# Expert columns of the slots: fetched one at a time, three slots ahead, instead of in batches of thirteen

**Profiler page.** The page is one execution under the profiler, slowest core; times in us unless marked ns, Lnnn a source line. Parts: engine busy times, 40 slices in busy tenths (PEclk is TensorE's granted clock), DMA queues, the critical chain, the costliest instruction groups (busy, mean ns, idle before and its releaser), DMA issues.

```text
span 357.0 us, 5950 instructions
## 1 busy us (share of the span) xinstructions
PE 254.3 (71%) x1474; PEld 191.7 (54%) x1474; DVE 239.0 (67%) x774; ACT 137.0 (38%) x279; POOL 168.5 (47%) x154
## 2 busy tenths in 40 slices
PE   0015686899989899898999985109899699799100
PEld 0005542647646475474866554108899599799000
DVE  1357547594987979879595257746688098578285
ACT  1002355467665656556576441003333133233000
POOL 3768546454668587653515041730355145435300
PEclk9999889899999999999999999557999699899755
DMA  7454158222212248120101044452345144432397
GB/s 213 68 103 132 16 142 240 47 30 32 30 18 72 29 101 255 15 76 0 60 0 46 15 133 163 142 140 51 109 137 135 47 124 103 132 91 87 94 340 279
DMA packets 30654, 36.13 MB, mean 101 GB/s; under 512 B 3999, under 2 KB 28321, under 8 KB 30369
## 3 DMA queue, kind: packets, MB, share of 16 engines
q1 hardware_dynamic: 17968, 18.94, 18.3%
q0 software_dynamic: 8016, 12.63, 15.0%
q10 hardware_dynamic: 4640, 4.21, 3.6%
HBM read 23.26 MB, written 13.42 MB: 103 GB/s over the span
## 4 chain that ended last, share of the span: by engine, by line
PE 32%; DVE 22%; DMA 14%; POOL 13%; issue 11%; ACT 4%; DVEq 1%; SPq 1%; POOLq 0%; ACTq 0%
PE ps L468 7%; POOL x_rows L444 6%; PE ps L533 6%; PE ps L470 6%; PE ps L469 6%; POOL h L357 4%; DMA raw<-y_rows 3%; DMA vz<-x_rows 3%; DMA h<-w_word,widx 3%; DMA h<-w_seg,sidx 3%; PE ps L681 2%; PE ps L702 2%; DVE h L1309 2%; DVE bn L951 1%; POOL qst L431 1%
## 5 line engine op out<-in xcount | busy, mean ns | idle before, releaser
L533 PE MATMUL ps<-prob,vz 128*128 128x512 f32 x128 | 64.5, 624 | 5.9 <-ACT prob L765 5.8
L450 POOL DMA_INDIRECT y_rows<-yd,to_row x39 | 38.2, 980 | 59.9 <-DVE yd L1298 50.9
L444 POOL DMA_INDIRECT x_rows<-rows,dest x32 | 35.3, 1102 | 29.6 <-DVE dest L1133 21.1
L743 ACT ACTIVATE xT_hi<-ps 128x256 fp32r<-128x256 f32 (+1 forms) x47 | 19.8, 421 | 76.3 <-PE ps L681 46.9
L533 PEld LDWEIGHTS ps<-prob,vz 128*128 128x128 f32 x128 | 23.4, 199 | 25.7 <-ACT prob L765 13.1
L765 ACT ACTIVATE prob<-ps 128x512 f32<-128x512 f32 x64 | 34.8, 598 | 3.6 <-PE ps L520 3.6
L518 PE MATMUL ps<-qT,kpad 128*128 128x512 f32 x64 | 31.9, 552 | 3.3 <-ACT kpad L743 2.3
L468 PE MATMUL ps<-w_hi,xT_hi 128*128 x78 | 26.8, 343 | 7.1 <-issue 5.4
L357 POOL DMA_INDIRECT h<-w_word,widx x16 | 25.5, 1594 | 9.0 <-DMA h<-w_pos 5.5
L357 POOL DMA_INDIRECT h<-w_seg,sidx x16 | 25.2, 1575 | 4.9 <-issue 2.8
L1277 DVE TENSOR_TENSOR y<-ps,prob 128x256 f32<-128x256 f32 x39 | 16.3, 418 | 16.6 <-issue 14.2
(11 more groups left out here) (141 smaller groups left out, 701.9 us busy)
## 6 DMA issues: line engine op xcount, KB each, us to landing
vz<-x_rows SPq DMA_DIRECT2D x39, 129.0 KB, 2.3
raw<-w SPq DMA_DIRECT2D x4, 1024.0 KB, 7.6
raw<-y_rows SPq DMA_DIRECT2D x16, 256.0 KB, 5.6
prob<-b SPq DMA_DIRECT2D x2, 1024.0 KB, 7.3
out<-h ACTq DMA_DIRECT2D x8, 256.0 KB, 5.3
h<-w_pos SPq DMA_DIRECT2D x3, 512.0 KB, 3.8
x_rows<-pad_rows ACTq DMA_DIRECT2D x1, 903.0 KB, 5.4
y_rows<-yd,to_row POOLq DMA_INDIRECT x39, 3.1
```

The lines of the kernel that those rows point to most:

```text
L444: nc.gpsimd.indirect_dma_start(out=x_rows, out_offset=bass.IndirectOffsetOnAxis(ap=dest[:, t, k:k + 1], axis=0), in_=rows[:, t % (2 * RBUF ...
L450: nc.gpsimd.indirect_dma_start(out=y_rows, out_offset=bass.IndirectOffsetOnAxis(ap=to_row[:, t:t + 1], axis=0), in_=slot_y[:, n, :], in_of ...
L533: ins = nc.tensor.matmul(bank(V_BANK), vz[:, p % 2, a, g * P:(g + 1) * P], prob[:, a, g, :], start=(g == 0), stop=(g == KVH - 1))
L743: nc.scalar.activation(out_ap, in_ap, ACT.Copy).then_inc(done, 1)
```

**Starting point.**

| | before |
|---|---|
| time, median of 3 (lowest to highest) | 355.15 us (354.84 to 357.3) |
| span of the profiled execution | 357.0 us |
| PE (TensorE) busy | 254.3 us, 71% |
| DVE (VectorE) busy | 239.0 us, 67% |
| ACT (ScalarE) busy | 137.0 us, 38% |
| POOL (GpSimd) busy | 168.5 us, 47% |
| chain that ended last | PE 32%, DVE 22%, DMA 14%, POOL 13%, issue 11% |

**Computes.**

```python
h = tok(x, mask)                                   # word + position + segment, layernorm
h = h + attn(layernorm(h))
xf = layernorm(h).reshape(2048, 256)
scores = xf @ W_gate + b_gate                      # 8 experts
topk_val, topk_idx = top_k(scores, 2)
hid = relu(xf @ W1[e] + b1[e])                     # 256 -> 256, for each chosen expert e
y   = hid @ W2[e] + b2[e]
h = h + sum over the two experts of topk_val * y
```

**Change tried.** The columns of slots 0 to 2 are loaded ahead of the loop. At the end of step `s` of the loop, on both engines, the column of slot `s+4` is loaded by itself; `column(s)` only looks up a value that is there. Six older values are kept instead of two. Nothing else is changed.

```diff
-LOADED = SLOTS // 3
+AHEAD = 3
...
-    def __call__(self, s):
-        if s not in self.values:
-            a, b = s, min(s + (LOADED if s else XBUF), SLOTS)
+    def fetch(self, a, b):
+        if a < SLOTS:
             _, values = self.nc.values_load_multi_w_load_instructions(
                 self.table[0:1, a:b], engines=[self.engine], min_val=0, max_val=self.max_val,
                 skip_runtime_bounds_check_because="the table is worked out within the bounds")
-            self.values = dict(zip(range(a, b), values)) | {k: v for k, v in self.values.items() if k > a - 3}
+            self.values = dict(zip(range(a, b), values)) | {k: v for k, v in self.values.items() if k > a - 6}
+
+    def __call__(self, s):
         return self.values[s]
...
             column = SlotValues(nc, slot_col, mybir.EngineType.PE, (EXPERTS - 1) * D)
+            column.fetch(0, AHEAD)
             for s in range(-2, SLOTS + 1):
...
                 if s >= 1:
                     down(s - 1, (s - 1) % 2, column(s - 1))
+                if s >= -1:
+                    column.fetch(s + 1 + AHEAD, s + 2 + AHEAD)
...
             column = SlotValues(nc, slot_col, mybir.EngineType.DVE, (EXPERTS - 1) * D)
+            column.fetch(0, AHEAD)
             for s in range(-2, SLOTS + 1):
...
                     V.tensor_tensor(slot_y[:, m % YBUF, :], ps[:, 6 + m % 2, 0:D], b2_f[:, bass.ds(column(m), D)],
                                     ALU.add).then_inc(slot_out_ready, 1)
+                if s >= -1:
+                    column.fetch(s + 1 + AHEAD, s + 2 + AHEAD)
```

**After the run.** The kernel now needs 2.6% less time.

| | before | after |
|---|---|---|
| time, median (lowest to highest) | 355.0 us (354.39 to 357.3), 4 runs | 347.19 us (346.41 to 347.9), 4 runs |
| ratio to before | | 0.9741, 95% interval 0.9708 to 0.9774 |
| span of the profiled execution | 357.0 us | 344.6 us |
| PE busy | 254.3 us, 71% | 249.5 us, 72% |
| DVE busy | 239.0 us, 67% | 240.6 us, 70% |

The kernel is faster by 7.8 us of median.

A forecast was written before the change was run, and what follows sets the result against it. The prediction took TensorE as the bound where the change acts, apart from the batch loads. Its sum was 355.15 - 13.5 - 0.5 + 3.6 = 344.8 us; it predicted 344.5 us, range 340.5 to 350.5 us.

The forecast's parts named there:

- That the batches lie on the path: At the batch loads: TensorE loads, multiplies, then VectorE loads; TensorE has no idle time in which to catch up.
- The size of the batches' cost: At the three batch loads: about 13.5 us lost, out of 14.2 us that VectorE's bias addition waited on issue.
- The ratio it names: At the worst batch, a step of 8.61 us instead of 1.83: 6.8 us of a 7.05 us wait were lost.
- The price of single loads: 36 added loads on each engine, 0.3 to 0.5 us each; 0.1 us a slot not hidden, 3.6 us.
- The first load out from behind the first product: At the first load: taking it from behind the first product saves about 0.5 us more.
- The strongest way to end slower: If TensorE's sequencer doesn't run ahead, 36 loads cost 18 us against 14 saved: about 359 us; slower by over 1% 0.05.

**Why the prediction was right, and which terms were off.**

I had forecast 344.5 us with a range of 340.5 to 350.5 us; the kernel takes 347.19 us instead of 355.0. The main cause of the gain is the one named: the loads of thirteen and nine expert columns into registers stood open on TensorE and VectorE, and the change removes them. A slot is 128 rows of one expert, and a step, the time from one slot to the next, is 1.85 us ordinarily. In a second trace of the kernel before, the three steps in which a batch was loaded took 11.45 us more than three ordinary steps; after the change there is no such step, and the wait of VectorE's bias addition on nothing but issue falls from 12.3 us in that trace to nothing.

**That the batches lie on the path, as a chain of TensorE's load, the product and VectorE's load: right.** With single loads on TensorE alone the excess of the batch steps fell from 11.45 to 5.8 us and the kernel took 0.9913 of the time before; with single loads on VectorE alone it fell to 8.2 us, and the ratio was 0.9846 (its ten runs scattered from 348.65 to 355.71 us). Each engine's batches cost something by themselves. That they came late was little of the harm: with batches of thirteen fetched three slots ahead on both engines the kernel took 353.65 us against 356.19, and at the second batch TensorE then stood idle for 3.00 us and had a mean granted clock of 0.64 in the 8 us around it.

**What the forecast left out of the chain: TensorE's clock.** It priced the step as it was measured, so the sum is not wrong by it, but it named only the loads. At the second batch of thirteen TensorE stood idle for 2.80 us, its granted clock was 0.50 behind that (its lower level, 1.2 GHz), and the product between the two loads took 1.66 us, about 1 us more than an ordinary one. With batches of twelve the loads were shorter and the granted clock stayed at 1.00 around all three batches.

**Why the batches were so dear: I had taken their length from the rows without asking for its reason.** One rule fits the loads of the slot loop: from a start at a multiple of four in the table, values are cheap in whole fours; from any other start each is paid for singly. Thirteen values from slot 4 took TensorE 1.13 us, thirteen from slot 17 took it 3.47 us. When the batches of the kernel before were made twelve long, so that they start at slots 4, 16 and 28, TensorE's later loads fell from 3.47 and 2.91 us to 1.25 and 1.57 us, and the kernel took 348.56 us against 356.33: 7.8 us from one number, with the batches still late and still behind the product. A repetition of the changed kernel in the same comparison gained 9.6 us, so that is four fifths of the gain. What single loads take away is, for the most part, the length of the later two batches. What hasn't been separated is the place in the table from the numbers of the registers that a batch is loaded into, which moved with it.

**The size of the batches' cost: 13.5 us forecast, 11.5 measured.** This is the term that made the forecast too low. (The ratio it names, 6.8 of 7.05 us applied to 14.2 us, gives 13.7 us, and the sum would be 344.6 instead of 344.8 us.) It was taken from one profiled execution whose span, 357.0 us, was long: the second trace spans 354.5 us, with waits of 12.3 instead of 14.2 us. In the other runs the time of a run lies 1.8 to 2.0 us above its span, so an execution with a span of 357.0 us would take at least 358.8 us, above each of the 36 times measured for the kernel before (354.39 to 357.96 us).

**The price of single loads: 0.1 us a slot allowed, 3.6 us in all; right in kind and nearly in size.** TensorE does 151 matmuls in 18.00 us after the change, 1.91 us a slot instead of 1.83; 0.08 us in 36 slots are 2.9 us. It is TensorE's alone: with single loads only on VectorE the slots kept 158 matmuls in 18.00 us, with single loads only on TensorE they had 151. VectorE's load, 0.30 to 0.32 us, is hidden behind its last addition. On TensorE the loads vary from 0.30 to 0.70 us, and the price goes with their length: in two traces of single loads the 22 under 0.33 us delayed the next product by 0.01 us on average, the 24 over 0.45 us by 0.12 us, and all together by 0.06 us of the 0.08 us a slot. Why they vary wasn't found. The run that was to double each load tested nothing, as its second load was dropped from the program.

**The first load out from behind the first product: 0.5 us forecast, gained there and not kept.** From the start of the first `xT_lo` (the low part of a slot's rows, made by VectorE) to the first bias addition it was 3.1 us in both traces of before and 2.5 us after. But from the first `xT_lo` to the sixth it was 8.8 and 9.4 us before, 9.3 us after and 9.9 us in the repetition, so nothing of it is left beyond the scatter.

**The strongest way to end slower, each single load fully open at 0.5 us, did not come about.** TensorE's sequencer runs ahead of its matmuls: a load of 0.30 us is covered all but whole (0.01 us on average), and one of over 0.45 us costs 0.12 us, not 0.5.

The sum by measured terms: 11.5 us saved, 2.9 us paid, less about 0.4 us, because a batch was followed by a step of 1.70 instead of 1.85 us, makes 8.2 us. The medians differ by 7.8 us in the first comparison and by 9.6 us in the repetition, and the stage of the experts is shorter by 8.3 and 7.7 us; what lies beyond that is outside the stage and was not looked into.

**What to carry to other kernels.**

Before a batch of register loads is moved or split, look at each load's own duration and at where in the table it starts: here thirteen values cost TensorE 1.13 us from slot 4 and 3.47 us from slot 17. Loads of one value, spread over the loop, are hidden by an engine with slack and cost a twentieth of a slot on one without; batches that start at multiples of four came within 1.4 to 1.8 us of that with one changed number. Count the clock into a stall: behind 2.80 us of idle TensorE's granted clock was 0.50. And take the size of a stall from two traces of the kernel before: one may be of a long execution.

**What the runs showed of the hardware that I had not expected.**

- A register load from SBUF: one value 0.30 us, four from slot 0 0.53 us on TensorE, twelve from slot 4 or 16 0.85 us on VectorE, thirteen from slot 4 1.12 to 1.37 us, eleven from slot 28 1.46 us, thirteen from slot 17 2.96 us, nine from slot 30 2.07 us. From a start at a multiple of four twelve values cost 0.07 us each, from slot 17 thirteen cost 0.23 us each. The Trainium skill, "Runtime: NRT & Kernel Launch", section "Instruction fetch mechanics", gives about 200 ns a register for such loads, in bulk too, and speaks of loads from HBM; the batches here that start at no multiple of four, from SBUF, are near that figure, and the others are three times as cheap.
- The same load isn't always as long. The thirteen values from slot 17 took VectorE 2.96 us in both traces of before, where TensorE loaded nothing beside it, and 3.21 and 3.53 us in two kernels where TensorE did; the nine from slot 30 took 2.07 us and then 2.68 and 2.41 us. Whether the neighbour is the reason wasn't tested.
- The load of slots 0 to 2 in the kernel after, at 231 us beside the last scatters of rows, took 2.32 us on TensorE and 2.01 us on VectorE, more than twelve values elsewhere. It cost nothing, as TensorE was waiting for its rows. Four values (slots 0 to 3) loaded at the same place, in the kernel with early batches, took only 1.15 and 1.29 us, and at 241 us 0.53 us: three are dearer than four, which fits the rule of whole fours, and either is dearer at 231 us than later. Why loads are so long there stays open.
- The cost of a stall on TensorE goes on behind it: with the batches fetched early, after 3.00 us of idle, the granted clock was 0.64 in the 8 us around it and 0.86 in the 4 us behind, and the next two steps took 3.41 and 2.82 us instead of 1.85.
